# The last stage of a two-layer kernel: chosen rows by one-hot products from SBUF, compact keys and values per four heads, probabilities turned on TensorE, work in two halves

### Which function is being tuned?

```
def _L1_ffn_ref(x, attention_mask, position_ids, router_w, router_b, wq, wk, wv, wo, w1, w2, ln1, ln2):
    ...
    weights = (x @ router_w)[..., 0] + router_b[0]
    k = int(CAP * s)                                  # 32 of 256
    topv, topi = jax.lax.top_k(weights, k)
    sel_mask = (weights > topv[:, -1][:, None]).astype(x.dtype)
    kc = k - 1
    sel_idx = jnp.sort(topi[:, :kc], axis=1)
    x_sel, pos_sel, w_sel = x[bidx, sel_idx], position_ids[bidx, sel_idx], weights[bidx, sel_idx]
    m_sel = m[bidx[:, :, None], sel_idx[:, :, None], sel_idx[:, None, :]]
    hn = rmsnorm(x_sel, ln1)
    q = rope(heads(hn @ wq), pos_sel)                 # 16 heads of 8
    kk = rope(heads(hn @ wk), pos_sel)
    v = heads(hn @ wv)
    a = softmax(q @ kk.T / sqrt(hd) + m_sel)
    o = (a @ v) @ wo
    x1 = x_sel + o
    x2 = x1 + gelu(rmsnorm(x1, ln2) @ w1) @ w2
    out = zeros_like(x).at[bidx, sel_idx].set(x2 * w_sel[..., None])
    return out + x * (1.0 - sel_mask)[..., None]
x = x + _L1_ffn_ref(_layernorm(x, axis=-1), ...)
```

### What was edited?

The normalised input of the last stage is kept in SBUF by the attention phase, with the position beside it as a 129th column, and the copy of x in device memory is no longer written. The chosen rows are products of a one-hot matrix with the rows in SBUF; only the mask's rows are still gathered. The keys are laid out per four heads (32 partitions of the contraction), the values per four heads as a block-diagonal 128x32 tile. The softmax runs in eight units of 128x512, each four groups by four heads, with transposes on TensorE, the exponential on ScalarE and the division after the product with the values. The groups go through the stage as two halves of four, with hand-written orders on each engine. Cut to its core:

```diff
-            def store_x(s, p, r):
-                after(sp, y_added, s + 1)
-                sp.dma_start(by_token(keep["x_rows"], s), x_sb[:, bass.ds(s * TPS, TPS), :]).then_inc(x_stored[p], 16)
-
...
-                    ins = nc.scalar.activation(h3[:, p, t], x_sb[:, s * TPS + t, :], ACT.Identity,
+                    ins = nc.scalar.activation(given[:, s * TPS + t, 0:D], x_sb[:, s * TPS + t, :], ACT.Identity,
...
-        work, w_tok = keep["h2"], keep["w_tok"]
+        x_sb, table, w_tok = keep["x"], keep["h2"], keep["w_tok"]
...
+            sp.dma_start(pos_i[:], w["d_position"]).then_inc(pos_loaded, 16)
...
+            gather_masks(range(0, 5))
+            inv_root(0)
+            gather_masks(range(5, 6))
             inv_root(1)
-            positions(range(2, 6))
+            gather_masks(range(6, G))
             inv_root(2)
-            positions(range(6, G))
-            gather(lambda g: mask_rows[:, g], w["d_mask"], rows_ids, mask_in)
-            for g in by_pool:
...
-            for g in by_pool:
-                spread_k(nc.gpsimd, pool, g, k_spread_pool)
-            pool.wait_ge(top_score_done, 1)
-            subtract_max(nc.gpsimd, 0).then_inc(less_max, 1)
-            pool.wait_ge(total_done, 1)
-            normalise(nc.gpsimd, 1).then_inc(normed, 1)
             inv_root(3)
             for g in range(G):
-                pool.wait_ge(result_done, g // HG + 1)
-                nc.gpsimd.indirect_dma_start(out, index(rows, g), square[:, g], None).then_inc(scattered, 16)
+                if g % 2 == 0:
+                    pool.wait_ge(result_done, g // 2 + 1)
+                nc.gpsimd.indirect_dma_start(out, index(rows, g), result[:, g], None).then_inc(scattered, 16)
...
+            for half in range(2):
+                v.tensor_tensor(spread_i[:, some_b[half]], top_i[:].unsqueeze(1).to_broadcast([B, B // 2, SEL]),
+                                ident[0:B, some_b[half]].unsqueeze(2).to_broadcast([B, B // 2, SEL]), ALU.mult
+                                ).then_inc(spread_done, 1)
...
+            v.tensor_copy(table[:, :, D], pos_i[:]).then_inc(pos_ready, 1)
+
+            def mark(half):
+                dve.wait_ge(bcast_done, half + 1)
+                for c in range(TPS):
+                    ins = v.tensor_scalar(one_hot[:, c, half * 512:(half + 1) * 512], ps[:, 1 + half],
+                                          t["d_column"][:, c:c + 1], None, ALU.is_equal)
+                ins.then_inc(one_hot_done, 1)
+
+            mark(0)
+            chained(v.tensor_scalar(coef_row[:], top[:], top[:, SEL - 1:SEL], None, ALU.is_gt))
+            v.tensor_scalar(coef_row[:], coef_row[:], -1.0, 1.0, ALU.mult, ALU.add).then_inc(top_done, 1)
...
+            norm(0)
...
-            for n, g in enumerate(by_dve):
-                if n == 1:
-                    dve.wait_ge(mask_in, 16 * G)
-                    v.tensor_scalar(mask_rows, mask_rows, -3.0e38, None, ALU.max).then_inc(clamped, 1)
-                spread_k(v, dve, g, k_spread_dve)
...
-            for half, gs in enumerate(halves):
-                for g in range(half * HG, (half + 1) * HG):
-                    if half == 1 and g == HG:
-                        dve.wait_ge(normed, 1)
-                    after(dve, oT_done, g - 1)
-                    for b in range(GB):
-                        rows_b = slice(b * SEL, (b + 1) * SEL)
-                        ins = v.transpose(probT[rows_b, g % 2, :, rows_b], prob[rows_b, g])
-                    ins.then_inc(probT_done, 1)
...
+            def block_v(g):
+                dve.wait_ge(v_done, g + 1)
+                v.tensor_tensor(v_block[:, g].rearrange("p b a h e -> p (b a) h e"),
+                                ps[:, V_BANK[g]].rearrange("p (n h e) -> p n h e", h=HQ, e=AD),
+                                t["d_own_v"][:].unsqueeze(1).unsqueeze(3).to_broadcast([P, GB * QUADS, HQ, AD]), ALU.mult
+                                ).then_inc(v_ready, 1)
+
+            def less_top(u):
+                gs = unit_groups(u)
+                dve.wait_ge(score_done, u // QUADS + 1)
+                dve.wait_ge(mask_copied, u // QUADS + 1)
+                chained(v.tensor_tensor(prob[:, u], unit_bank(u).rearrange("p (g h j) -> p g h j", g=HG, h=HQ),
+                                        mask[:, gs].unsqueeze(2).to_broadcast([P, HG, HQ, SEL]), ALU.add))
+                chained(v.tensor_reduce(top_score[:, u], prob[:, u], AX.X, ALU.max))
+                v.tensor_tensor(prob[:, u], prob[:, u], top_score[:, u].unsqueeze(3).to_broadcast([P, HG, HQ, SEL]),
+                                ALU.subtract).then_inc(less_max, 1)
+
+            def summed(u):
+                dve.wait_ge(exp_done, u + 1)
+                chained(v.tensor_reduce(total[:, u], prob[:, u], AX.X, ALU.add))
+                chained(v.reciprocal(total[:, u], total[:, u]))
+
+            def normalised(u):
+                dve.wait_ge(o_done, u + 1)
+                v.tensor_tensor(o_tok[:, unit_groups(u), u % QUADS].rearrange("p g (h e) -> p g h e", e=AD),
+                                unit_bank(u)[:, 0:P].rearrange("p (g h e) -> p g h e", g=HG, e=AD),
+                                total[:, u].unsqueeze(3).to_broadcast([P, HG, HQ, AD]), ALU.mult).then_inc(normed, 1)
+
...
+            clamp(0)
+            dve.wait_ge(rope_ready, 1)
+            rope(0)
+            clamp(1)
+            rope(1)
+            less_top(0)
+            block_v(0)
+            less_top(1)
+            block_v(1)
+            block_v(2)
+            summed(0)
+            block_v(3)
+            less_top(2)
+            summed(1)
+            normalised(0)
+            less_top(3)
+            summed(2)
+            normalised(1)
+            summed(3)
+            less_top(4)
+            normalised(2)
+            normalised(3)
+            block_v(4)
+            block_v(5)
+            less_top(5)
+            block_v(6)
+            block_v(7)
+            summed(4)
+            add_y(0)
+            less_top(6)
+            mean_square(2)
+            normalised(4)
+            summed(5)
+            less_top(7)
+            norm2(0)
+            normalised(5)
+            summed(6)
+            normalised(6)
+            summed(7)
+            normalised(7)
+            add_y(1)
+            base(0)
+            mean_square(3)
+            norm2(1)
+            for n in range(2):
+                finish(n)
+            base(1)
+            for n in range(2, 4):
+                finish(n)
...
+            def squares(n, wait, value):
+                for i in range(HG):
+                    g = n % 2 * HG + i
+                    if wait is h_done:
+                        act.wait_ge(wait, g // 2 * 2 + 2)
+                    nc.scalar.activation(square[:, g], value(g), ACT.Square, accum_out=ss[:, n // 2, g:g + 1]
+                                         ).then_inc(squared, 1)
...
+            def block_k(half, heads):
+                for h in heads:
+                    ins = nc.scalar.activation(k_block[:, half * HG * GB:(half + 1) * HG * GB, h],
+                                               ps[:, 3].rearrange("p (n j) -> p n j", j=SEL), ACT.Copy,
+                                               scale=t["d_own_k"][:, h:h + 1])
+                    if h == HQ - 1:
+                        ins.then_inc(k_ready, 1)
+
+            def exponential(u):
+                act.wait_ge(less_max, u + 1)
+                nc.scalar.activation(prob[:, u], prob[:, u], ACT.Exp).then_inc(exp_done, 1)
+
+            def copy_probT(u):
+                act.wait_ge(probT_done, u + 1)
+                nc.scalar.copy(prob_T[:, u].rearrange("p g i -> p (g i)"), unit_bank(u)).then_inc(probT_copied, 1)
...
+            def select(bank_columns, value, width, g):
+
+                for b in range(GB):
+                    s = g * GB + b
+                    for c in range(TPS):
+                        ins = nc.tensor.matmul(bank_columns(slice(b * SEL, (b + 1) * SEL)),
+                                               one_hot[:, c, s * SEL:(s + 1) * SEL], value[:, s * TPS + c, 0:width],
+                                               start=c == 0, stop=c == TPS - 1)
+                return ins
...
+            def scores(half):
+                pe.wait_ge(k_ready, half + 1)
+                for i in range(HG):
+                    g = half * HG + i
+                    for k in range(QUADS):
+                        for b in range(GB):
+                            a = (b + k) % QUADS
+                            rows_a = slice(a * SEL, (a + 1) * SEL)
+                            rows_b = slice(b * SEL, (b + 1) * SEL)
+                            ins = nc.tensor.matmul(ps[rows_b, BANK[half * QUADS + a], i * P:(i + 1) * P],
+                                                   qT[rows_a, g, rows_b],
+                                                   k_block[rows_a, g * GB + b].rearrange("p h j -> p (h j)"),
```

(199 more changed lines are left out.)

481 lines of the change are left out of this document (223 added, 258 removed).

### Where does the old version spend its time?

How to read it: one execution, slowest core, us unless ns; L and a number is a source line. 1 busy time by engine, 2 the same in 40 slices (tenths; PEclk the granted TensorE clock), 3 DMA queues, 4 the chain that set the end, 5 groups by cost and what they waited for, 6 DMA issues and landing times. The chain is left out here.

```text
span 1214.6 us, 30223 instructions
## 1 busy us (share of the span) xinstructions
PE 993.4 (82%) x9163; PEld 717.4 (59%) x9164; DVE 750.6 (62%) x1520; ACT 632.8 (52%) x1294; POOL 752.0 (62%) x1551
## 2 busy tenths in 40 slices
PE   5588888866888999827999999999999999316265
PEld 4477777745876766614666666666666665104053
DVE  4366666663433444315778887777777777348981
ACT  4355565521112444322788888888888887304112
POOL 4355656536552555655788888888888884475302
PEclk9799999968999999955999999999999999757677
DMA  5710000031112233154444444444444442101000
GB/s 191 272 47 0 0 0 0 2 100 45 40 42 66 82 82 84 53 163 120 124 126 135 132 131 131 131 131 131 132 132 131 135 140 88 58 18 35 1 1 18
DMA packets 93019, 104.80 MB, mean 86 GB/s; under 512 B 11199, under 2 KB 76831, under 8 KB 92575
## 3 DMA queue, kind: packets, MB, share of 16 engines
q1 hardware_dynamic: 85614, 82.73, 23.6%
q0 software_dynamic: 5760, 11.68, 3.0%
q10 hardware_dynamic: 1584, 9.60, 2.0%
HBM read 62.48 MB, written 40.67 MB: 85 GB/s over the span
## 5 line engine op out<-in xcount | busy, mean ns | idle before, releaser
L1309 DVE TENSOR_REDUCE a_neg_max<-a_slot 128x4 f32<-128x1024 f32 x256 | 301.6, 1220 | 87.7 <-PE a_slot L1451 84.5
L1396 ACT ACTIVATE a_pT<-a_slot 128x1024 f32<-128x1024 f32 x256 | 255.7, 1026 | 15.5 <-PE a_slot L1467 14.0
L1467 PE MATMUL a_slot<-a_q_stack,a_k_stack 75*128 75x256 bf16 x1024 | 155.9, 275 | 3.9 <-issue 1.7
L1451 PE MATMUL a_slot<-a_k_stack,a_q_stack 72*128 72x256 bf16 x1024 | 148.9, 280 | 10.1 <-DMA a_k_stack<-part_dram 8.0
L1482 PE MATMUL a_ps_o<-a_pT,a_v_pad 128*32 128x256 f32 x2048 | 137.9, 387 | 0.0
L317 DVE TENSOR_TENSOR r_score<-ps_score,r_decay 128x512 f32<-128x512 f32 x128 | 85.0, 687 | 73.9 <-PE ps_score L473 70.5
L1451 PEld LDWEIGHTS a_slot<-a_k_stack,a_q_stack 72*128 72x128 bf16 x1024 | 93.1, 99 | 51.6 <-issue 22.0
L697 POOL DMA_INDIRECT y_rows<-m_total,m_token x80 | 76.8, 960 | 66.3 <-issue 49.8
L1467 PEld LDWEIGHTS a_slot<-a_q_stack,a_k_stack 75*128 75x128 bf16 x1024 | 91.3, 98 | 34.0 <-DVE a_neg_max L1309 9.9
L380 ACT ACTIVATE r_h<-x,r_shift,r_rstd 128x128 f32 (+1 forms) x128 | 56.2, 486 | 79.4 <-POOL r_shift L244 66.9
L690 POOL DMA_INDIRECT sorted_in<-h,m_slot x64 | 62.6, 979 | 54.7 <-DVE h L724 36.2
(11 more groups left out here) (293 smaller groups left out, 2255.0 us busy)
## 6 DMA issues: line engine op xcount, KB each, us to landing
a_q_stack<-part_dram SPq DMA_DIRECT2D x64, 288.0 KB
a_k_stack<-part_dram SPq DMA_DIRECT2D x64, 288.0 KB
part_dram<-a_part SPq DMA_DIRECT2D x64, 192.0 KB
sorted_in<-h ACTq DMA_DIRECT2D x10, 528.0 KB, 17.5
m_xe<-sorted_in SPq DMA_DIRECT2D x40, 132.0 KB
expert_up<-in_eu_dram ACTq DMA_DIRECT2D x1, 4096.0 KB, 13.9
part_dram<-a_part SPq DMA_DIRECT2D x64, 64.0 KB
x_rows<-x SPq DMA_DIRECT2D x32, 128.0 KB, 2.2
```

Source lines behind the costliest of these rows:

```text
L1309: nc.vector.tensor_reduce(neg_max[:, p, half, t, g * UNIT:(g + 1) * UNIT], slots[SLOT_OF["m", j]][:], AX.X, ALU.max, negate=True).then_inc ...
L1396: nc.scalar.activation(pT[:, j % PT_RING], slots[SLOT_OF["e", j]][:], ACT.Exp).then_inc(e_read, 1)
L1451: ins = nc.tensor.matmul(slots[SLOT_OF["m", j]][:, q], q_stack[0:QK_ROWS, p, half, head, t * P:(t + 1) * P], k_stack[0:QK_ROWS, p, half, h ...
L1467: ins = nc.tensor.matmul(slots[SLOT_OF["e", j]][:, q], k_stack[0:EXP_ROWS, p, half, head, t * P:(t + 1) * P], q_stack[0:EXP_ROWS, p, half, ...
```

### What were the times without the change?

| what | us |
|---|---|
| time, median of 3 runs (1210.71 to 1214.55) | 1211.1 |
| the profiled execution: its own time | 1216.37 |
| its span | 1214.6 |
| last stage in the trace: first product of the chain L1976 | 1057.32 |
| VectorE busy in 1120 to 1160 (40 us) | 39.42 |
| VectorE, TensorE busy in 1160 to 1180 | 16.38, 13.77 |
| GpSimd, power for the inverse roots, L1764, 128x8, mean of 3 | 1.98 |
| VectorE add from PSUM, 128x512, L1924, mean | 0.69 |
| granted TensorE clock in 1060 to 1080, 1080 to 1100, 1140 to 1160 | 0.50, 0.60, 0.50 |
| granted TensorE clock in 1160 to 1180 | 0.93 |

### What did the forecast say?

The last stage's chain, 147 us from first gather to end with nothing overlapping the phase before, was taken as the bound; savings of 17, 17 and 11 us sum to 45 off 1211, giving 1166 us, between 1152 and 1184.

### What happened to the run time?

New time over old: 0.9619, so faster.

The kernel now takes 1166.52 us (median of 4 runs, 1163.83 to 1169.04) against 1212.76 us before (4 runs, 1210.71 to 1214.55). The ratio is 0.9619, with a 95% interval of 0.9583 to 0.9655. The profiled execution took 1169.04 us, its span is 1167.3 us.

A forecast was written before the change was run, and what follows sets the result against it.

The forecast's parts named there:

- The first two terms: Last stage: row choice to second rotation, 42 us, 17 saved; then until projected values return, 66 us to 49, 17 saved.
- the third: Last stage's tail of 38.7 us from 1175.9: about 28 remain exposed, 11 saved.
- Sixteen gathers go and the selection takes 6 to 9 us: Row choice: sixteen GpSimd gathers, about 1.25 us each, give way to 64 products taking 6 to 9 us at half clock.
- The second rotation's addition, 4.07 us: End of the first part: the addition took 4.07 us beside GpSimd, which now has no such work.
- VectorE keeps about 33 us of work in the middle part: Passes 18 us, value blocks 5.5, small operations and waits 6, first half's end 3; filling and stalls add 16, giving 49.
- Only the second half's feed-forward and four scatters remain exposed: Tail: with four scatters instead of eight after the first result, 38.7 us becomes about 28, 11 saved.
- The phase before loses one store per sequence: Phase before the last stage: one store fewer per sequence, counted as nothing.
- The danger named: TensorE's fixed queue blocks VectorE; units take 12 us, not 6; no gain, 1214 us; chances 0.02 same, 0.02 slower.

### Why was the prediction right, and where its account was not?

The forecast was 1166 us, between 1152 and 1184, and 1166.52 was measured. Its split was close: it expected 17, 17 and 11 us off three parts of the last stage, and the trace has 18.5, 19.1 and 10.2. The first part runs from the choice of the rows to the end of the second rotation, the middle part (scores, softmax, values) to the last addition of the projected attention output, and the tail from there to the end. The first two terms rest on the mechanism that the runs show; that the third came out is luck, as its mechanism failed.

The main cause is that serial work left VectorE and GpSimd, the two engines that held the chain one after the other. Of 47.8 us gained in the stage:

- 16.0 us are the transposes of the probabilities. With VectorE given its 32 transposes again (TensorE doing its own as well), the middle part took 63.1 us instead of 47.1, and the kernel 1185.75 us instead of 1166.52. This is the largest single piece. The granted clock in it also fell, from 0.89 to 0.78, and what that cost is open.
- 15.1 us are the choice of rows by products. With the sixteen gathers put back, the first part took 38.9 us instead of 23.8, and the kernel 1181.94 us. By an estimate from two rows, 1.8 of them are one projection at a granted clock of 0.50 (3.78 us instead of 1.99) after TensorE had waited for the gathers.
- 11.5 us are the keys: 8.7 us in the middle part, as the kernel before with compact keys and the scores over them alone took 57.5 instead of 66.2 us there, and 2.8 us in the addition of the second rotation, 1.23 instead of 4.07 us once GpSimd no longer spreads keys beside it. The same effect is in the 8.7, with a share that was not measured by itself: two key blocks on VectorE took 10.61 us beside GpSimd's and 4.48 without. The time of that kernel says 15.4 us, with an interval of 10 to 21.
- 7.7 us are a shorter tail for all eight groups together, 31.0 instead of 38.7 us. 3.4 of them are the results written in pairs with the residual added ahead, as the kernel before with this alone shows (1.6 to 7.8 us by the interval of its time). The rest lies mostly ahead of the last products: from the addition of the projected output to the first transpose it took 8.07 us before (1175.89 to 1183.96) and 4.50 in one tail (1133.98 to 1138.48), with the squares on ScalarE, no separate reduction, and steps by halves. TensorE's clock has a share in it: the eight transposes took 1.94 us before at a granted 0.50 and twice 0.66 in one tail at 1.00, and the sixteen passes behind them (a pass is one matrix multiplication instruction) 8.28 us against 7.13. How the rest divides among squares, reduction and halves was not tested.
- 1.4 us in the first two parts are not assigned to anything (0.6 and 0.8, what is left of 18.5 and 19.1). Some pieces were taken out of the changed kernel and others put into the kernel before, each read from single traces, so a sum this close does not show each piece to 1 us.
- 3.9 us are given back by the order in halves: the first half's tail between the units costs the middle part 6.4 us (47.1 against 40.7) and saves the tail only 2.5 (28.5 against 31.0). The middle part took 47.1 to 47.7 us in three traces with that order (in one the gathers were put back, in one the row products of x left out). The intervals of the two times, 1166.52 and 1162.99 us, overlap.

Point by point:

- Sixteen gathers go and the selection takes 6 to 9 us: right. It ran from 1067.92 to 1076.23, 8.3 us. The Trainium skill, TensorEngine Tiling (Array Packing), Key Properties, says that different tiles of the array can run in parallel. The trace agrees: 55 passes over 129 columns with 32 output columns took 1.98 us at a granted clock of 1.00, 0.036 each, against 0.165 for one over 128 columns with 128 output columns (four in 0.66 us). All 128 took 7.5 us, the first 64 of them at a granted 0.60.
- The second rotation's addition, 4.07 us, was slow because of GpSimd beside it: right, and shown by the compact keys alone. The Trainium skill, GPSIMD Engine Reference, Specifications, says that GpSimd shares SBUF interfaces with VectorE, with contention for VectorE instructions that have two SBUF inputs. The addition has two, and agrees.
- VectorE keeps about 33 us of work in the middle part, and filling and stalls add 16: right as a sum, with VectorE busy for 31.3 of 47.1 us, but with errors that cancel. The four softmax passes, put at 18 us, took 21.9, since each unit's instruction of 512 elements takes 0.69 us; the small operations and the first half's end, put at 9 with semaphore waits, took about 6.
- Only the second half's feed-forward and four scatters remain exposed, which saves 11 us: this step failed, and that its size came out is luck. With the first half's tail moved behind the last unit the kernel took 1162.99 us, no more than 1166.52. What the overlap hid it cost elsewhere: the units waited for it, and the second half's transposes stood 2.9 us behind the first half's last products. Even with all eight groups in one tail, the tail took 31.0 us against 38.7 before: the saving came from a shorter chain ahead of the last products and earlier scatters.
- The phase before loses one store per sequence, counted as nothing: nothing shows against it. The stage's first product starts at 1057.32 us before and 1057.92 now, but in four kernels with the same earlier phases it starts anywhere from 1055.47 to 1058.49, so a cost below 3 us would not be seen.
- The danger named, TensorE's one fixed queue blocking VectorE between the units, so that one takes 12 us rather than 6: it did not come; the middle part comes to 5.9 us for each of its eight units. With 5.2 us of row products left out, the middle part took 47.7 us, no less than 47.1. The queue paces the tail instead: it took 24.0 us instead of 28.5, of which 2.8 are the second half's row products, which stand within its feed-forward in the queue, and 1.6 a higher granted clock in the first half's last products (1.00 against 0.69). The time of the whole moved by 3.2 us, with intervals that overlap.

That transposes of 128x128 belong on TensorE when PSUM is a fitting place for them is a rule of the Trainium skill, VectorE: DVE Perf Modes, Rules for kernel authors. Here four transposes took 0.66 us on TensorE and 0.59 for the copy on ScalarE, against 2.84 us of VectorE for the same 128x512 elements.

### What carries over to other kernels?

When one engine holds the chain, look for work on it that idle engines can take in another form: a gather that is a product with a one-hot matrix, a transpose that is a product with the identity. Price an overlap in both places before counting it: what is put between the steps of a chain on an in-order queue delays that chain, and here it cost 6.4 us to save 2.5. When several terms of a sum come out right together, one of them may still be right for another reason, and a run that undoes only that term tells.

### What did the runs show that was not expected?

The granted clock can differ where two kernels run the same instructions. From 1076 to 1088 it was 1.00 (2.4 GHz) in the changed kernel and 0.57, mostly at the lower level of 1.2 GHz, in the one with added transposes, which come only later (its stage starts 2.4 us earlier); eight passes of the second projection took 1.99 us in one and 3.77 in the other. The changed kernel:

```profile
1076.00:1088.00 12.00, 7.68 (x83) 5.94 (x83) 9.26 (x27) 4.63 (x16) 5.62 (x5) 1.00 0.11 34
```

```profile
1084.07 1.99 PE d_ps L2127 x8
```

The kernel with added transposes:

```profile
1076.00:1088.00 12.00, 9.85 (x32) 7.44 (x33) 8.62 (x22) 2.14 (x7) 4.51 (x4) 0.57 0.11 33
```

```profile
1083.58 3.77 PE d_ps L2131 x8
```

In both, TensorE had run the second half of the row products at a granted 1.00 and then waited for the normalised rows, some 2.4 us. The Trainium skill, TensorE: Matmul & The Clock Gate, Part 1, says that the throttled state is the default, that activity releases it, and that the moment varies from run to run. The traces agree: the granted clock was 0.50 ahead of the row products in both and rose to 1.00 within them; behind the wait it stayed there in one and fell back to 0.50 in the other (1078.16 to 1081.9). The first part took 27.3 instead of 23.8 us, so a difference of 3 us between single traces of this stage need not be the effect of an edit.

Choosing rows by products kept the clock up in the first part (0.93, and 0.58 before), but nothing behind that part depends on it: with the gathers put back the clock was 0.60 there, and the middle part still took 47.6 us at 0.89.

Products of 32x32 tiles overlap further than those of 128x32: 128 passes over 128 columns for the scores of one half took 2.81 us for the first half in the changed kernel, at a granted 0.50, and 1.90 for the second at 1.00, so 0.022 and 0.015 us for each pass. The value projection with 128x32 tiles took 1.88 us for 64 passes over as many columns at 1.00 (from 1117.09), 0.029 each.
